# Two graph layers: host layout of adj's transpose in units, a wider far part for panel 3, earlier row sums, and a second bank for a mix product

**Profiler page.** One profiled execution on the slowest core, in us unless ns is written; L12 is line 12 of the kernel. 1 busy time (PEld: TensorE's weight loads), 2 busy tenths in 40 slices (PEclk: granted clock), 3 DMA queues, 4 the chain that ended last, 5 costly groups with the idle time before them and its releaser, 6 DMA issues.

```text
span 583.1 us, 6651 instructions
## 1 busy us (share of the span) xinstructions
PE 529.4 (91%) x1988; PEld 355.8 (61%) x1988; DVE 447.3 (77%) x788; ACT 302.9 (52%) x517; POOL 100.7 (17%) x116
## 2 busy tenths in 40 slices
PE   0952996999999999999999999898899999999997
PEld 0310443444444665767777777675688787888885
DVE  2558686889879666957678989788788888888885
ACT  3344304030104427456576777685767666677673
POOL 0000000000000000014556656789000000000000
PEclk9967798999999999999999999899999999999999
DMA  8999999999877877600000000008899999999931
GB/s 346 399 409 409 396 397 417 395 411 375 311 278 257 289 286 250 216 1 2 0 2 1 1 1 2 0 0 274 312 376 380 386 372 385 385 375 383 377 141 32
DMA packets 62541, 146.20 MB, mean 251 GB/s; under 512 B 2689, under 2 KB 9009, under 8 KB 59953
## 3 DMA queue, kind: packets, MB, share of 16 engines
q1 hardware_dynamic: 57376, 142.62, 65.6%
q10 hardware_dynamic: 5136, 3.24, 1.9%
HBM read 143.75 MB, written 2.10 MB: 250 GB/s over the span
## 4 chain that ended last, share of the span: by engine, by line
PE 63%; DMA 11%; POOL 8%; DVE 7%; issue 5%; ACT 3%; SPq 3%; POOLq 0%; DVEq 0%; ACTq 0%
PE ps L1222 18%; PE ps L1153 15%; PE ps L1228 10%; DMA slots<-adj 6%; PE ps L1205 4%; PE ps L1122 4%; POOL accs L509 4%; PE ps L1124 4%; PE ps L1123 4%; DMA slots<-adj_t 3%; DMA strips<-adj_t 2%; POOL accs L511 2%; PE ps L1264 2%; SPq L413 2%; ACT slots L564 1%
## 5 line engine op out<-in xcount | busy, mean ns | idle before, releaser
L1027 DVE TENSOR_TENSOR adj_lo<-units,adj_hi 128x2048 fp32r<-128x2048 f32 x64 | 149.2, 2335 | 31.6 <-ACT adj_hi L680 31.4
L680 ACT ACTIVATE adj_hi<-units 128x2048 fp32r<-128x2048 f32 x64 | 122.7, 1921 | 53.8 <-PE ps L1228 53.8
L1153 PE MATMUL ps<-strips,feat 128*128 128x512 f32 x248 | 120.2, 633 | 23.1 <-ACT feat L558 23.1
L1222 PE MATMUL ps<-adj_hi,mixed_hi 128*128 128x512 f32 x256 | 100.8, 394 | 2.6 <-ACT adj_hi L680 2.6
L1153 PEld LDWEIGHTS ps<-strips,feat 128*128 128x128 f32 x248 | 50.0, 204 | 86.2 <-issue 76.3
L1222 PE MATMUL ps<-adj_hi,mixed_lo 128*128 128x512 f32 x256 | 100.0, 390 | 0.0
L509 POOL TENSOR_TENSOR accs<-accs,prods 128x512 f32<-128x512 f32 x32 | 45.3, 1416 | 301.8 <-DVE accs L1017 301.8
L669 ACT ACTIVATE prods<-ps,node 128x128 f32<-128x128 f32 x256 | 69.6, 384 | 19.5 <-PE ps L1124 18.4
L1228 PE MATMUL ps<-adj_lo,mixed_hi 128*128 128x512 f32 x256 | 71.0, 399 | 1.2 <-DVE adj_lo L1027 1.2
L1122 PE MATMUL ps<-w_hi,h_hi 128*128 128x512 f32 x128 | 54.6, 426 | 3.7 <-DVE accs L1017 3.7
L1222 PEld LDWEIGHTS ps<-adj_hi,mixed_hi 128*128 128x128 f32 x256 | 48.1, 188 | 13.5 <-ACT adj_hi L680 3.4
(11 more groups left out here) (122 smaller groups left out, 622.5 us busy)
## 6 DMA issues: line engine op xcount, KB each, us to landing
units<-adj_t SPq DMA_DIRECT2D x64, 1024.0 KB, 6.4
slots<-adj_t SPq DMA_DIRECT2D x25, 1024.0 KB, 11.8
slots<-adj SPq DMA_DIRECT2D x4, 2048.0 KB, 17.3
strips<-adj_t SPq DMA_DIRECT2D x5, 1280.0 KB, 18.4
strips<-adj_t SPq DMA_DIRECT2D x4, 1536.0 KB, 18.4
strips<-adj_t SPq DMA_DIRECT2D x3, 1792.0 KB, 13.7
strips<-adj_t SPq DMA_DIRECT2D x4, 1024.0 KB, 13.4
strips<-adj_t SPq DMA_DIRECT2D x8, 512.0 KB, 4.4
```

The costliest lines, as they stand in the source:

```text
L680: nc.scalar.activation(adj_hi[u % 2][:, :], unit[u], ACT.Copy).then_inc(s_hi, 1)
L1027: nc.vector.tensor_tensor(adj_lo[u % 2][:, :], unit[u], adj_hi[u % 2][:, :].bitcast(F32), ALU.subtract).then_inc(s_lo, 1)
L1153: ins = nc.tensor.matmul(total[c][:, :], feat[:, k, :], chunk_of(k, c), start=k == 0, stop=False)
L1222: nc.tensor.matmul(out_bank[h][:, :], m, adj_hi[u % 2][:, j * CH:(j + 1) * CH], start=False, stop=False)
```

**Starting point.**

- median of 3 runs: 585.65 us (584.88 to 587.91)
- profiled execution, its time / its span: 584.86 us / 583.1 us
- PE busy: 529.4 us (91%)
- DVE busy: 447.3 us (77%)
- ACT busy: 302.9 us (52%)
- POOL busy: 100.7 us (17%)
- DMA packets: 62541, 146.20 MB; under 2 KB 9009, under 8 KB 59953
- units<-adj_t, 64 issues of 1 MB, issue to landing: 6.4 us
- slots<-adj_t, 25 issues of 1 MB, issue to landing: 11.8 us

**Computes.**

```python
d = jnp.sum(adj, axis=1) ** (-0.5)
h = jnp.maximum(_layernorm(x), 0.0)
x = x + ((adj * d[:, None] * d[None, :]) @ h) @ W.T        # layer 0
h = jnp.maximum(_layernorm(x), 0.0)
node = h @ W1
hw = jnp.einsum('nc,kcf->nkf', h, W2)
mix = jnp.einsum('nk,nkf->nf', node, hw)
x = x + jax.nn.relu(adj @ mix + node @ b)                  # layer 1
```

**Modification.** The host also hands over adj's transpose ordered by unit, so that a unit's 4 x 512 values of one partition lie together in memory (8 KB) where they were four pieces of 2 KB; x and W2 are handed over in the order of their tiles in SBUF too. Panel 3 keeps units 3 to 5 only; its unit (6, 3) is summed with the far part, whose rows become 1024 wide, and is loaded once more, as a unit, ahead of the strips of group 5. The far part of panel 3 moves to slots 7 and 8 and waits for step 8 of PE. Row sums stand earlier in PE's order, and degrees earlier in DVE's. For group 7 one more column (2) is multiplied in halves. In groups 5 to 7 the odd tiles of q = 3 go to bank 5. DVE's loop over the groups is written out. The w2 load and some half-unit copies change their places on ACT and DVE.

```diff
...
              (7, 1): 0, (7, 2): 2, (7, 3): 6}
-FAR_SLOT = {1: 4, 2: 3, 3: 4}
+FAR_SLOT = {1: 4, 2: 3, 3: 7}
 X_LOTS = [(28, 32), (0, 16), (16, 28)]
 LAST_UNITS = [(1, 5), (5, 5), (3, 7), (4, 7), (7, 7), (0, 8), (2, 8), (6, 8)]
 E = 3
-W2_AT = 11
-CUT = {5: (2, 3, 4), 6: (2, 3, 4, 5), 7: (3, 4, 5, 6)}
+def kept(q):
+    return 2 if q == 3 else E
+AGAIN = (6, 3)
+CUT = {5: (2, 3, 4), 6: (2, 3, 4, 5), 7: (2, 3, 4, 5, 6)}
 HALVES = [(_p, _c, _j) for _p in CUT for _c in CUT[_p] for _j in range(2)]
-HIGH_AT = [12, 14, 16, 18, 20, 12] + [18, 20, 14, 16, 12, 14, 16, 12] + [0, 2, 4, 6, 8, 10, 0, 2]
+HIGH_AT = [12, 14, 16, 18, 20, 12] + [18, 20, 14, 16, 12, 14, 16, 12] + [0, 2, 4, 6, 8, 10, 0, 2, 4, 6]
 FIRST = 4
...
 assert LAST_AT[4, 3][1] == 32
-def two_graph_layers(nc, x_in, adj, adj_t, w_t, w1, w2, b, out):
-    N, F = x_in.shape
+def two_graph_layers(nc, x_in, adj, adj_t, adj_u, w_t, w1, w2, b, out):
+    F, N = x_in.shape
     K = w1.shape[1]
     T = N // P
     CH = 512
...
     STACK = [h * ROOM for h in range(3)]
     LOW = slice(ROOM, 2 * ROOM)
     B_LOW = slice(2 * ROOM, 3 * ROOM)
+    SPARE = 5
     SPLIT = [G - 1, 2 * G - 1]
...
         ps_y, ps_node = ps[6], ps[6]
         ps_t, ps_node_t = ps[7], ps[7]
-        def mix_bank(q, t):
+        def mix_bank(q, t, g=0):
+            if q == 3 and t % 2 and SPARE <= g and (g, t) != (NC - 1, G - 1):
+                return ps[5]
             return ps[4] if q == 2 and t % 2 else ps[q]
+        def bank_back(q, t, g):
+            if q == 2:
+                return 2
+            if q == 3 and SPARE <= g and (g, t) not in ((SPARE, 0), (NC - 1, G - 1)):
+                return 2
+            return 1
         def scalar_banks(t):
             return [0, 1]
...
         s_panel = [[sem(f"panel_landed{h}{i}") for i in range(E + 1)] for h in range(2)]
         s_piece = [sem(f"strip_piece_landed{i}") for i in range(len(SPLIT))]
         s_ring = [sem(f"strip_landed{i}") for i in range(RS)]
+        s_again = sem("unit_landed_again")
         s_unit = [sem(f"unit_landed{i}") for i in range(NU)]
         s_const = sem("constants_set")
         s_natsum = sem("natural_part_summed")
...
         s_out = sem("result_stored")
         block = ctx.enter_context(nc.Block())
-        adj_u = adj_t.rearrange("(u j p) i -> u p j i", j=UJ, p=P)
+        def unit_source(u, c):
+            return adj_u[u * NC * P:(u + 1) * NC * P, :][bass.ds(c * P, P), :]
         def tile(buf, t):
             return buf[:, t * P:(t + 1) * P]
...
             return G * group_at(k // G) + k % G
         def panel_places(q):
-            return range(q, min(q + E, NC - 1) + 1)
+            return range(q, min(q + kept(q), NC - 1) + 1)
         def strip_runs(k):
...
             return slot_run(2 * (k % 2), 2)
         def far_width(q):
-            return (NC - 1 - (q + E)) * CH
+            return (NC - 1 - (q + kept(q))) * CH
         def far_of(q, t):
             n = far_width(q)
-            return slot_run(FAR_SLOT[q], NC - 1 - (q + E))[:, t * n:(t + 1) * n]
+            return slot_run(FAR_SLOT[q], NC - 1 - (q + kept(q)))[:, t * n:(t + 1) * n]
         def halves_of(p):
...
             def load_far(q, first=0, end=G):
                 for t in range(first, end):
-                    a, b_ = (group_at(q) * G + t) * P, (q + E) * CH
+                    a, b_ = (group_at(q) * G + t) * P, (q + kept(q)) * CH
                     sp.dma_start(far_of(q, t), adj[a:a + P, b_:b_ + far_width(q)]).then_inc(s_far[t], 16)
             def load_panel(q):
-                c = group_at(q) * CH
                 for i, p in enumerate(panel_places(q)):
-                    sp.dma_start(slots[:, UNIT_SLOT[p, q], :].rearrange("p (j i) -> p j i", j=UJ),
-                                 adj_u[group_at(p)][:, :, c:c + CH]).then_inc(s_panel[q % 2][i], 16)
+                    sp.dma_start(slots[:, UNIT_SLOT[p, q], :],
+                                 unit_source(group_at(p), group_at(q))).then_inc(s_panel[q % 2][i], 16)
             def load_last_rows():
                 for q in range(1, NM - E):
-                    c = group_at(q) * CH
-                    sp.dma_start(slots[:, UNIT_SLOT[NM, q], :].rearrange("p (j i) -> p j i", j=UJ),
-                                 adj_u[group_at(NM)][:, :, c:c + CH]).then_inc(s_last_rows, 16)
+                    sp.dma_start(slots[:, UNIT_SLOT[NM, q], :],
+                                 unit_source(group_at(NM), group_at(q))).then_inc(s_last_rows, 16)
             def load_x(lot):
                 a, b_ = X_LOTS[lot]
-                sp.dma_start(xs[:, a * P:b_ * P].rearrange("p (t f) -> p t f", f=F),
-                             x_in[a * P:b_ * P, :].rearrange("(t p) f -> p t f", p=P)).then_inc(s_x[lot], 16)
+                sp.dma_start(xs[:, a * P:b_ * P], x_in[:, a * P:b_ * P]).then_inc(s_x[lot], 16)
             def load_strips(a, b_):
                 for k in range(a, b_):
                     load_strip(k)
             def load_unit(u, c):
-                sp.dma_start(unit[u].rearrange("p (j i) -> p j i", j=UJ),
-                             adj_u[u][:, :, bass.ds(c, CH)]).then_inc(s_unit[u], 16)
+                sp.dma_start(unit[u], unit_source(u, c)).then_inc(s_unit[u], 16)
             def load_last_units(place):
                 for u, p in LAST_UNITS:
                     if p == place:
-                        load_unit(u, NM * CH)
+                        load_unit(u, NM)
             load_x(0)
             for k in range(G):
...
             load_strips(2 * G, 3 * G)
             sp.wait_ge(s_natsum, 3 * G)
             load_panel(3)
+            sp.wait_ge(s_step, 2 * G)
             load_far(3)
             load_strips(3 * G, 4 * G)
...
                 load_panel(q)
                 if q == 4:
                     load_x(2)
+                if q == AGAIN[0] - 1:
+                    sp.dma_start(slots[:, UNIT_SLOT[AGAIN], :],
+                                 unit_source(group_at(AGAIN[0]), group_at(AGAIN[1]))).then_inc(s_again, 16)
                 if q < NM:
                     load_strips(q * G, (q + 1) * G)
                 else:
...
             with sp.Fori(1, NC) as c:
                 for u in range(NU):
                     sp.wait_ge(s_lo, c * NU + (u + 1 - NU))
-                    load_unit(u, (c - 1) * CH)
+                    load_unit(u, c - 1)
             sp.wait_ge(s_out, 16 * NC)
         @block.gpsimd
...
             for dst in [w1_hi[:, r:r + K] for r in STACK] + [w1_both[:, 0:K]]:
                 nc.scalar.activation(dst, w1_raw[:, :], ACT.Copy).then_inc(s_w1, 1)
             nc.scalar.activation(b_three[:, :], b_raw[:, :], ACT.Copy).then_inc(s_b, 1)
+            def roots(q):
+                act.wait_ge(s_rows, q)
+                nc.scalar.activation(root[:, q * G:(q + 1) * G], rows[:, q * G:(q + 1) * G], ACT.Sqrt,
+                                     bias=zero[:, 0:1]).then_inc(s_root, 1)
             def features_high(q):
                 act.wait_ge(s_feat, (q + 1) * G)
                 nc.scalar.activation(feat_split(q)[0],
...
                         act.wait_ge(s_far[t], 16 * q)
                         nc.scalar.activation(far_of(q, t), far_of(q, t), ACT.Copy,
                                              accum_out=natsum[:, q, t:t + 1]).then_inc(s_natsum, 1)
-                act.wait_ge(s_rows, q)
-                nc.scalar.activation(root[:, q * G:(q + 1) * G], rows[:, q * G:(q + 1) * G], ACT.Sqrt,
-                                     bias=zero[:, 0:1]).then_inc(s_root, 1)
+                roots(q)
+                if q == NM:
+                    first, end = halves_of(q - 1)
+                    act.wait_ge(s_half, first + 2)
+                    act.dma_start(w2_raw[:, :], w2).then_inc(s_w, 16)
+                    for n in range(first + 5, end):
+                        half_high_part(n)
                 act.wait_ge(s_coef, G + q)
                 for t in range(G):
                     features(q * G + t, q % 2)
...
                     act.wait_ge(s_step, LATE)
                     act.wait_ge(s_strip_added, LATE)
+                if q == NM - 1:
+                    end = first + 5
                 if q == NM:
+                    act.wait_ge(s_last_rows, 16 * (NM - E - 1))
                     act.wait_ge(s_step, NM * G)
                     act.wait_ge(s_strip_added, NM * G)
-                    end = first + 2
+                    end = first + 4
                 for n in range(first, end):
                     half_high_part(n)
-                    if n == W2_AT:
-                        act.wait_ge(s_half, first + 2)
-                        act.dma_start(w2_raw[:, :].rearrange("c (k f) -> c k f", f=F),
-                                      w2.rearrange("k c f -> c k f")).then_inc(s_w, 16)
             def leave_psum(c):
                 act.wait_ge(s_done, c + 1)
...
             act.wait_ge(s_done, 1)
             nc.scalar.activation(prop_g[:, :], total[0][:, :], ACT.Copy).then_inc(s_pg, 1)
```

(62 more changed lines are left out.)

**After the run.** Run time went down by 1.2%.

The kernel after takes 578.06 us, median of 4 runs (577.55 to 580.41), beside 585.56 us of the kernel before on the same chip: a ratio of 0.9884, 95% interval 0.9858 to 0.9910, or 7.5 us less. Its profiled execution has a span of 575.8 us, 7.3 us less than that of before.

The account below looks back on a forecast made before the run. DMA was taken to bound the kernel up to about 127 us, then PE, with some 6.5 us lost to exchange with other engines around 350 to 410 us. Gains 3 + 0.8 + 2.2 = 6 us gave 579.6 us, range 574.0 to 584.5.

Parts of the forecast that it names:

- Contiguous units and earlier sums: Up to about 127 us, DMA-bound: faster unit loads, with sums moved up, bring perhaps 3 us to the path.
- The 8% that the step gave units for longer packets: Unit loads: short packets cost about 8% of DMA rate, so loads of panels 1 to 3 save 2.5 us.
- The contiguous x: Early lots of x, 2560 packets of 512 B: may give 1 us more of DMA time.
- The column in halves: Column newly split on PE: four full products, two records each, become three shorter records each, saving 0.8 us.
- Bank 5 and the written-out loop: Groups 5 to 7: of 6.5 us PE idle, 3.7 are waits for DVE's reads; 2.2 us taken as gain.
- The last stage gives nothing: Last stage, where PE limits, busy 30.00 of 30 us: faster units give nothing.
- The strongest way to the other side: Step 8 wait, second unit load and earlier row sums each delay PE 2 to 3 us: 589 us; slower 0.05.
- the sum of 6 us: Whole kernel: 3 us from loads and sums, 0.8 from the halved column, 2.2 from bank 5 and the loop.

**Why the prediction was right, and which steps of it were off.**

The prediction said 579.6 us (574.0 to 584.5), faster; measured were 578.06 us beside 585.56. The main cause lies in two places. Layer 0's first product with W, behind its first finished column, comes 4.0 us earlier (at 226.46 us of the trace instead of 230.48). There PE's products of group 2 begin 2.36 us earlier, since PE's row sums no longer stand behind its products and the far part, on which group 2's features then hang, has been summed by 95.95 us instead of 97.74; the sums of panel 3, ready at 118.7 us instead of 123.7, and the features behind them hold PE for 0.17 us and no longer for 0.96; and a wait of 0.87 us for the last group's features is gone. In the stage of the groups, 3.2 us shorter (137.67 us from POOL's first merge to its last instead of 140.84), PE no longer waits for bank 3, and its clock did not fall.

- *Contiguous units and earlier sums bring 3 us ahead of 150 us.* Right in size: PE's row sums of panel 4 come 3.4 us earlier (147.24 to 143.81). The layout is needed for it: with the units read in pieces of 2 KB again, and all else as after, the kernel took 582.56 us (ratio 0.9951 instead of 0.9884). The 8% that the step gave units for longer packets was too much: in the last stage, where only units are loaded, the rate at full use rose by 3 to 6% (367 to 377 and 363 to 386 GB/s in two windows). And PE's waits for features, in which the step saw its room, did not shrink: they grew from 25.3 to 27.5 us in 0 to 270 us; ahead of group 2's products, for one, PE is done 3.7 us sooner and the features come only 2.4 us sooner.
- *The contiguous x may give 1 us more.* Not seen: the first row sums, which stand behind those loads, come at 58.61 us instead of 58.89, and between 57.6 and 59.0 us in five other kernels with the contiguous x.
- *What the sum left out: the narrower panel and the last group's features.* The prediction had no term for panel 3's fourth unit. With panel 3 whole again the kernel took 582.52 us (ratio 0.9960). Its trace shows two DVE steps of 1.23 us more at the end of panel 3's sum, but PE was late there itself and waited only 0.34 us, so how the loss comes about is not shown. With the row sums of panels 2 and 3 alone put back behind PE's later products it took 581.40 us (ratio 0.9936). So each of the three parts of layer 0's change (units, sums, panel), taken away alone, costs 3.0 to 4.4 us, together 11.3 us, more than the 4.0 us that layer 0 gained. Not all of that is the part's own: in the profiled executions 1.25 to 1.64 us of each loss lie in the stage of the groups, which these edits leave alone and where the clock fell, and 2.1 to 2.6 us are there when PE starts on the last strip of group 1 at 91 us, ahead of all that the late sums and the whole panel change. Between that strip and the first product with W the three lose 2.4, 1.8 and 1.1 us, where the change won 2.07 there. That fits a gain that is the latest of several legs and not a sum of parts: group 2's features waited for PE's row sums before and for the far part after. What each part is worth by itself stays open.
- *The column in halves brings 0.8 us.* The step failed: the saving is there on PE, but hardly reaches the end. The halved products stand between the first and the second product with W, which lie 6.35 us apart instead of 7.07, 0.7 us less; but PE then waits 0.37 us for a low part of DVE's, and at POOL's first merge the gain is 4.10 us where it was 4.02 ahead of the halved column. No run isolated it.
- *Bank 5 and the written-out loop bring 2.2 us.* The wait that the step names is the right one and is gone, but the stage won 3.2 us, and a good part of that is clock, which the prediction didn't price. Without bank 5 the kernel took 580.24 us, the stage was 140.22 us, and PE waited 2.29 us for DVE's read of bank 3 as before; the 0.62 us by which this is still shorter than before belong to the loop and the other edits of that stage. The other 2.55 us are bank and clock together. With bank 5, but with the clock fallen in group 6, three kernels needed 138.92 to 139.31 us for the stage, without such a fall two needed 137.67 and 137.69: 1.2 to 1.6 us of clock, 0.9 to 1.3 us of bank 5. A run of its own shows this price: the kernel before with its two waits there filled by idle products kept its clock and needed 139.43 us, 1.41 less, with all waits for the bank in place. The bank gave less than the 2.95 us of waits that it took away, because PE now waits 1.42 us for DVE's low part of h2 a little later:

```profile
367.77 0.28 PE L1208 MATMUL ps<-w_both,h_hi 128*128 128x32 f32 x1 [1.42 <-DVE h_lo L1016]
```

- *The last stage gives nothing.* Right: from POOL's last merge to the end of the span are 184.6 us in both.
- *The strongest way to the other side, delays by step 8, by the second load and by the sums in PE's way.* It did not come: between 130 and 240 us PE waits 0.6 us in all, before 0.9.

That the sum of 6 us came near the measured 7.5 is in part luck: the 0.8 us of the halved column hardly arrived, while the wait for the last group's features and the clock of group 6, 0.6 and 1.2 to 1.6 us, stood in no term.

The fall of the clock is read here as follows: in group 6 of the kernel before, products stand 0.43 us apart behind a wait of 2.35 us, and 0.23 us apart otherwise; the granted clock of 368 to 372 us is 0.57, so it is at its lower level, 1.2 GHz, for most of it. The Trainium skill, page "TensorE: Matmul & The Clock Gate", section "Wait — 56ns, not 53.3ns?", has 426.7 and 215.7 ns for 512 columns at the two levels; the trace agrees for the lower and has 227 ns at the upper. But a wait does not decide by its length: behind 1.42 us of waiting in the same place the clock stayed at 1.00 in the kernel after and fell to 0.50 (374 to 376 us) in the kernel with the late row sums. The 1.2 to 1.6 us of the clock in group 6 are thus in the profiled execution of the kernel after; its executions range from spans of 575.8 us (mean clock 0.982) to 578.6 us (0.973), and what each of them lost where stays open.

**What to carry to other kernels.**

Where an engine waits for the last of several legs (a landing, a chain of sums, a place in its own order), expect that one leg left long takes back most of the gain, and test by putting back one at a time. Do not add up the costs so measured (here 11.3 us where 4.0 were gained), and look in the trace where each of them stands, as a part may be a late landing or a lowered clock that the edit does not touch. Follow a saving past its own place: 0.7 us saved on PE by cheaper products were spent on a wait for DVE right behind them. Price a wait on PE with the clock behind it: here 1.4 us for a wait of 2.35. And look at the issuing queue as well as at the transfers when loads are cut in many pieces, but check what the next load waits for: 4.1 us less in the queue brought the strip behind it forward by 1.27 us.

**What the runs showed of the hardware.**

- Pieces of 2 KB cost DMA rate: units alone in 470 to 500 us moved 377 GB/s at a share of 1.04 before (363 at full use) and 386 at 1.00 after. The Trainium skill, page "DMA: Bandwidth & Descriptors", section "Specifications", names 512 B as the least transfer for line rate; between 2 KB and 8 KB the trace here still shows some 6% in that stretch (3% in 440 to 470 us, 367 and 377).
- Pieces also cost time in the queue that issues them: 6.18 us for four loads of 1 MB in 2 KB pieces, 2.05 us in 8 KB pieces; with the pieces put back 7.24 us. How much of this is the pieces' own and how much a wait for loads ahead in the queue is not shown: the four units of the first panel took 16.90 us before and 1.85 us after, but after, two loads behind them (far part of panel 1) took 11.74 us instead of 2.10.
- Whether the clock falls behind a short wait of PE changes from kernel to kernel with the same work around it (1.42 us in the kernel after, where it stayed at 1.00, and in that with the late row sums, where it fell to 0.50).
